# An attention and mixture-of-experts layer on one core: a shorter lead of the maxima, merged row copies, additions on GpSimd, and value products in two halves

**Trace summary.** How to read it: one execution, slowest core, us unless ns; L and a number is a source line. 1 busy time by engine, 2 the same in 40 slices (tenths; PEclk the granted TensorE clock), 3 DMA queues, 4 the chain that set the end, 5 groups by cost and what they waited for, 6 DMA issues and landing times. The chain is left out here.

```text
span 1003.3 us, 18763 instructions
## 1 busy us (share of the span) xinstructions
PE 955.4 (95%) x6840; PEld 363.7 (36%) x6840; DVE 868.6 (87%) x1905; ACT 705.0 (70%) x1390; POOL 254.9 (25%) x278
## 2 busy tenths in 40 slices
PE   3969999999999999999999999999999899999995
PEld 1112323323333323232323233232332256678764
DVE  5969999999898999999999989899999468917598
ACT  2047878788787888787878878787878765344466
POOL 4002031322313030303132231303011000066487
PEclk8579999999999999999999999999999989999998
DMA  5733536355454635353645545463501070411276
GB/s 162 208 74 118 118 118 138 122 113 153 125 138 110 150 122 118 117 118 117 138 129 106 159 123 140 112 147 118 107 24 33 2 213 2 179 42 46 89 236 201
DMA packets 105100, 119.99 MB, mean 120 GB/s; under 512 B 14320, under 2 KB 85360, under 8 KB 105008
## 3 DMA queue, kind: packets, MB, share of 16 engines
q1 hardware_dynamic: 101024, 110.51, 40.7%
q0 software_dynamic: 2480, 6.64, 2.7%
q10 hardware_dynamic: 1504, 1.64, 0.5%
HBM read 61.86 MB, written 56.10 MB: 118 GB/s over the span
## 5 line engine op out<-in xcount | busy, mean ns | idle before, releaser
L700 DVE TENSOR_REDUCE neg_max<-max_ps 128x1 f32<-128x512 f32 x1024 | 650.2, 679 | 59.8 <-PE max_ps L455 53.5
L585 ACT ACTIVATE probs<-ring_ps 128x512 f32<-128x512 f32 x1024 | 540.3, 602 | 150.3 <-PE ring_ps L473 150.1
L455 PE MATMUL max_ps<-k_main,q_main 64*128 64x512 bf16 x1024 | 379.0, 393 | 12.5 <-DMA q_main<-qk_rows 11.2
L473 PE MATMUL ring_ps<-q_tail,k_tail 64*128 64x512 bf16 x1024 | 318.1, 378 | 8.6 <-DMA q_tail<-max_part 8.6
L463 PE MATMUL ring_ps<-q_main,k_main 64*128 64x512 bf16 x1024 | 308.8, 381 | 1.7 <-ACT probs L585 1.2
L484 PE MATMUL pv_ps<-probs,v_ones 128*32 128x512 f32 x2048 | 272.8, 605 | 0.8 <-ACT probs L585 0.8
L463 PEld LDWEIGHTS ring_ps<-q_main,k_main 64*128 64x128 bf16 x1024 | 70.1, 94 | 270.9 <-ACT probs L585 223.8
L455 PEld LDWEIGHTS max_ps<-k_main,q_main 64*128 64x128 bf16 x1024 | 95.8, 94 | 134.0 <-DVE neg_max L700 80.3
L473 PEld LDWEIGHTS ring_ps<-q_tail,k_tail 64*128 64x128 bf16 x1024 | 95.1, 95 | 24.8 <-DMA q_tail<-max_part 9.2
L365 POOL TENSOR_TENSOR z_stage<-z,attn_out 128x512 f32<-128x512 f32 x15 | 19.4, 1295 | 296.9 <-issue 274.5
L484 PEld LDWEIGHTS pv_ps<-probs,v_ones 128*32 128x32 f32 x2048 | 40.3, 108 | 79.5 <-ACT probs L585 49.0
(11 more groups left out here) (188 smaller groups left out, 819.7 us busy)
## 6 DMA issues: line engine op xcount, KB each, us to landing
qk_rows<-part SPq DMA_DIRECT2D x93, 384.0 KB, 3.3
q_main<-qk_rows SPq DMA_DIRECT2D x62, 256.0 KB
k_main<-qk_rows SPq DMA_DIRECT2D x62, 256.0 KB
sum_rows<-zero_row SPq DMA_DIRECT2D x16, 512.0 KB, 3.4
x1T<-sum_rows SPq DMA_DIRECT2D x32, 256.0 KB, 3.5
x_rows<-z SPq DMA_DIRECT2D x16, 272.0 KB, 3.4
z<-in_L_attn_x SPq DMA_DIRECT2D x16, 256.0 KB, 8.5
xT<-in_xT POOLq DMA_DIRECT2D x15, 256.0 KB, 5.4
```

Of the source, the lines that this page charges most:

```text
L455: nc.tensor.matmul(max_ps[:, n % BANKS, :], q_main[c][rows, pair, t * P:(t + 1) * P], k_main[c][rows, pair, :], start=True, stop=True).the ...
L473: nc.tensor.matmul(exp_bank(b, n), k_tail[c][rows_of(j % 2), 2 * g + j // 2, t * P:(t + 1) * P], q_tail[c][rows_of(j % 2), 2 * g + j // 2, ...
L585: nc.scalar.activation(probs[u % 2][:, j, :], exp_bank(b, n), ACT.Exp, scale=SCALE).then_inc(exp_done, 1)
L700: nc.vector.tensor_reduce(neg_max[pair // HP][:, parity_of(slot), pair % HP, t:t + 1], max_ps[:, n % BANKS, :], AX.X, ALU.max, negate=True ...
```

**Old kernel.**

- Median of three runs: 1004.79 us
- The profiled execution's own time; its span: 1005.38 us; 1003.3 us
- Mean granted TensorE clock: 0.969 of full speed
- TensorE, busy: 955.4 us (95%)
- VectorE, busy: 868.6 us (87%)
- ScalarE, busy: 705.0 us (70%)
- GpSimd, busy: 254.9 us (25%)

**Task.**

```python
# x: (16, 512, 128) f32; 16 heads of 8; 8 experts of 320 slots, top 2 of 8
qkv = einsum('bse,ef->bsf', x, w_qkv)
attn = softmax(q @ k.T / sqrt(8), axis=-1)
x = layernorm(x + (attn @ v) @ w_out)
# feed-forward on all 8192 tokens
scores, experts = top_k(softmax(x @ Wr), 2)
y_fb = gelu(x @ fw1 + fb1) @ fw2 + fb2        # for tokens that overflow an expert
y_e = gelu(x[idx_e] @ W1[e] + b1[e]) @ W2[e] + b2[e]   # for each expert e
x = layernorm(x + sum of the two weighted y_e, or y_fb)
```

**Patch.** The lead of the maxima becomes 11 units, and side tasks from `max1` on move one unit later. The six row copies of a half become three, each into both groups of rows; the first of them are issued ahead of the loads for batch 1. In units with no side task, whose tile for the maxima is still to come and whose product doesn't begin an accumulation, the product with the values goes in two halves of 256 columns, one behind each chunk of scores. From unit 5 of the last batch on the ring has all seven banks. Four of the sixteen transposed chunks are made during the end of attention. At the end of the kernel GpSimd adds the two loaded rows of all 16 chunks, and normalises one tile of four per chunk where it did two; ScalarE normalises three.

```diff
-LEAD = 12
+LEAD = 11
+DEEP_UNIT = 5
+SOONER = 4
-    AT = {"norm1": 2, "outT": 3, "max1": 4, "proj": 6, "q": 7, "k": 9, "norm0": 10, "max0": 12, "v": 14}
+    AT = {"norm1": 2, "outT": 3, "max1": 5, "proj": 7, "q": 8, "k": 10, "norm0": 11, "max0": 13, "v": 15}
+    DEEP_FROM = len(RING) * (BATCH - 1) + exp_place[GROUP * DEEP_UNIT]
+    DEEP = [(DEEP_FROM + i) % RING_BANKS for i in range(RING_BANKS)] + list(range(RING_BANKS, RING_BANKS + BANKS))
+    def bank_no(n):
+        return n % RING_BANKS if n < DEEP_FROM else DEEP[(n - DEEP_FROM) % len(DEEP)]
...
-            for parity in range(2):
-                for n in range(PARTS):
-                    row = RG * parity + TAIL + n
-                    sp.dma_start(q_tail[c][row:row + 1, half * HP:(half + 1) * HP, :],
-                                 max_part[half][HP * ST * parity:HP * ST * (parity + 1), n, :]).then_inc(mrow_in[half], 16)
+            for n in range(PARTS):
+                row = TAIL + n
+                sp.dma_start(q_tail[c][row:row + RG + 1:RG, half * HP:(half + 1) * HP, :],
+                             max_part[half][:, n, :]).then_inc(mrow_in[half], 16)
...
+        rows(0, 0, 0)
         stack_load(sp, 1, 1, 0, (0, 1))
         stack_load(sp, 1, 1, 1, (0, 1))
-        rows(0, 0, 0)
...
-        def pv(b, v_slot, u):
+        def pv(b, v_slot, u, columns=slice(0, S)):
...
-                mm = nc.tensor.matmul(pv_ps[VW * j:VW * (j + 1), :], v_ones[v_slot][:, t, g * GROUP + j, :],
-                                      probs[u % 2][:, j, :], start=(u % HALF == 0), stop=(u % HALF == HALF - 1))
-            mm.then_inc(pv_done, 1)
+                mm = nc.tensor.matmul(pv_ps[VW * j:VW * (j + 1), columns], v_ones[v_slot][:, t, g * GROUP + j, :],
+                                      probs[u % 2][:, j, columns], start=(u % HALF == 0),
+                                      stop=(u % HALF == HALF - 1 and columns.stop == S))
+            if columns.stop == S:
+                mm.then_inc(pv_done, 1)
...
-            if pair == HP:
-                pe.wait_ge(misc_rd, PRO - 1)
-                t_max(0, 0, spare_bank)
+                if m == 2 * HP and i == 0:
+                    pe.wait_ge(misc_rd, PRO - 1)
+                    t_max(0, 0, spare_bank)
...
+                of = (b, c, u - 1) if u > 0 else (b - 1, 1 - c, UNITS - 1)
+                split = not task and ahead is not None and of[0] >= 0 and of[2] % HALF > 0
                 chunk(b, c, u, 0, ahead)
+                if split:
+                    pv(*of, slice(0, S // 2))
                 if task and not task.startswith("max"):
                     side_task(b, c, u, task)
                 chunk(b, c, u, 1, ahead)
...
-                if u > 0:
-                    pv(b, c, u - 1)
-                elif b > 0:
-                    pv(b - 1, 1 - c, UNITS - 1)
+                if split:
+                    pv(*of, slice(S // 2, S))
+                elif of[0] >= 0:
+                    pv(*of)
...
         pe.wait_ge(misc_rd, end)
+        sooner_T(0)
         t_norm(BATCH - 1, 1, spare_bank)
+        sooner_T(1)
         pe.wait_ge(misc_rd, end + 1)
         t_outT(1, spare_bank)
+        sooner_T(2)
         pe.wait_ge(misc_rd, end + 2)
         t_proj(spare_bank)
+        sooner_T(3)
...
-NORM_TILES = ST // 2
+NORM_TILES = ST - 1
...
-        add_second(0)
+        for k in range(*ROOTS[0]):
+            add_second(k)
         for j, (first, end) in enumerate(ROOTS):
-            if j + 1 < PAIRED:
-                add_second(j + 1)
+            if j + 1 < len(ROOTS):
+                add_second(ROOTS[j + 1][0])
             root(j, slice(first * ST, end * ST))
+            if j + 1 < len(ROOTS):
+                add_second(ROOTS[j + 1][0] + 1)
             if j > 0:
                 for k in range(*ROOTS[j - 1]):
                     normalise(k, j - 1)
...
-        for k in range(CHUNKS):
+        for k in range(SOONER, CHUNKS):
             chunk_T(k)
...
-            if k % 2 == 0 and k < 2 * PAIRED:
-                dve.wait_ge(second_added, k // 2 + 1)
-            else:
-                dve.wait_ge(sum_load[k % RING_LOADS], 32 * (k // RING_LOADS + 1))
-                step(vec.tensor_tensor(zb, zb, loaded(k, 1), ALU.add))
+            dve.wait_ge(second_added, k + 1)
             vec.tensor_tensor(zb, zb, loaded(k, 0), ALU.add).then_inc(sums_added, 1)
```

More of the change, by code:

```diff
@@ L37, with attention @@
 UNITS = NG * ST
+DEEP_UNIT = 5
+SOONER = 4
 EPS = 1e-5
 TWO_ONES = 1.0 + 0x3F80 / 2.0 ** 23
-def attention(nc, ctx, block, x_dram, wqkv_dram, wout_dram, xT_dram, ident, ident_dram, z, moments, rstd, attn_last, w_r, early_loads, choice_rows, zero):
+def attention(nc, ctx, block, x_dram, wqkv_dram, wout_dram, xT_dram, ident, ident_dram, z, moments, rstd, attn_last, w_r, early_loads, choice_rows, zero, x1T_sooner):
     def sb(name, shape, dt):
@@ L128, in attention @@
     rstd_done = sem("rstd_done")
+    first_normed = sem("first_normed")
+    sooner_wr = sem("sooner_wr")
+    sooner_rd = sem("sooner_rd")
     x_tok = x_dram.rearrange("b (t p) e -> b p t e", p=P)
-    AT = {"norm1": 2, "outT": 3, "max1": 4, "proj": 6, "q": 7, "k": 9, "norm0": 10, "max0": 12, "v": 14}
+    AT = {"norm1": 2, "outT": 3, "max1": 5, "proj": 7, "q": 8, "k": 10, "norm0": 11, "max0": 13, "v": 15}
     STATS, AGGREGATE = AT["k"], AT["v"]
@@ L145, in maxima_for @@
         if u < H - LEAD:
-            return b, c, (u + LEAD) // 2
+            return b, c, (u + LEAD) // 2, (u + LEAD) % 2 * 2
         if b < BATCH - 1:
-            return b + 1, 1 - c, (u - (H - LEAD)) // 2
+            return b + 1, 1 - c, (u + LEAD - H) // 2, (u + LEAD - H) % 2 * 2
         return None
@@ L164, in attention, with bank_at @@
     task_place = {i: p for p, (kind, i) in enumerate(RING) if kind == "misc"}
+    DEEP_FROM = len(RING) * (BATCH - 1) + exp_place[GROUP * DEEP_UNIT]
+    DEEP = [(DEEP_FROM + i) % RING_BANKS for i in range(RING_BANKS)] + list(range(RING_BANKS, RING_BANKS + BANKS))
+    def bank_no(n):
+        return n % RING_BANKS if n < DEEP_FROM else DEEP[(n - DEEP_FROM) % len(DEEP)]
+    def bank_at(b, place):
+        no = bank_no(len(RING) * b + place)
+        return ring_ps[:, no, :] if no < RING_BANKS else max_ps[:, no - RING_BANKS, :]
     def exp_bank(b, n):
-        return ring_ps[:, (len(RING) * b + exp_place[n]) % RING_BANKS, :]
+        return bank_at(b, exp_place[n])
     def task_bank(b, u):
-        return ring_ps[:, (len(RING) * b + task_place[u]) % RING_BANKS, :]
+        return bank_at(b, task_place[u])
+    spare_bank = ring_ps[:, SPARE_BANK, :]
     def first_bank(n):
         return ring_ps[:, (SPARE_BANK - n) % RING_BANKS, :]
-    spare_bank = ring_ps[:, SPARE_BANK, :]
     def last_in_bank(b, place):
[L179 to L183, removed]
+        n = len(RING) * b + place
+        for m in range(n - 1, max(n - 3 * len(DEEP), 0) - 1, -1):
+            of, (kind, i) = m // len(RING), RING[m % len(RING)]
+            if bank_no(m) == bank_no(n) and (kind == "exp" or has(TASK[i], of)):
                 return kind, of, i
-            place -= RING_BANKS
-        return None, 0, 0
+        return "max" if bank_no(n) >= RING_BANKS else None, 0, 0
     def before_bank(n):
@@ L400, in claim @@
                 pe.wait_ge(misc_rd, tasks_before(of, i) + 1)
+            elif kind == "max":
+                pe.wait_ge(max_done, TILES_B * BATCH)
             else:
@@ L470, in score_tail @@
             if u % (UNITS // 2) == 0 and j == 0:
-                pe.wait_ge(mrow_in[u // (UNITS // 2)], 96 * b + 96)
+                pe.wait_ge(mrow_in[u // (UNITS // 2)], 48 * b + 48)
             nc.tensor.matmul(exp_bank(b, n), k_tail[c][rows_of(j % 2), 2 * g + j // 2, t * P:(t + 1) * P],
                              q_tail[c][rows_of(j % 2), 2 * g + j // 2, :], start=False, stop=True).then_inc(scores_b, 1)
-        def pv(b, v_slot, u):
+        def pv(b, v_slot, u, columns=slice(0, S)):
             g, t = u // ST, u % ST
@@ L498, in _ @@
         pe.wait_ge(load_ident, 16)
-        for pair in range(LEAD // 2):
-            if pair == 0:
+        for m in range(LEAD):
+            if m == 0:
                 pe.wait_ge(first_in, 64)
-            elif pair == SOON:
+            elif m == 2 * SOON:
                 stacks_ready(0, 0, 0)
-            elif pair == HP:
+            elif m == 2 * HP:
                 stacks_ready(0, 0, 1)
-            for t in range(ST):
+            for i in range(2):
                 for slot in range(2):
-                    score_max(0, 0, pair, t, slot)
-            if pair == HP:
-                pe.wait_ge(misc_rd, PRO - 1)
-                t_max(0, 0, spare_bank)
+                    score_max(0, 0, m // 2, m % 2 * 2 + i, slot)
+                if m == 2 * HP and i == 0:
+                    pe.wait_ge(misc_rd, PRO - 1)
+                    t_max(0, 0, spare_bank)
         def chunk(b, c, u, i, ahead):
-            t = u % 2 * 2 + i
             score_exp(b, c, u, 2 * i)
             if ahead is not None:
```

(93 more changed lines are left out.)

**Forecast.** Four places, each with its own limit (VectorE's reductions pace the steady batches): 1004.8 - 8 - 3 - 3.5 - 3 + 6 = 993.3 us. Predicted 993 us, range 986 to 1000.

**Effect.** The edit cost 1.5% of the run time.

| | before | after |
|---|---|---|
| Median | 1004.47 us (4 runs) | 1020.71 us (4 runs, 1018.61 to 1022.01) |
| Ratio, 95% interval | | 1.0152 [1.0131, 1.0173] |
| Span of the profiled execution | 1003.3 us | 1016.8 us |
| TensorE, VectorE, ScalarE busy | 955.4, 868.6, 705.0 us | 966.1, 868.2, 718.8 us |
| GpSimd busy | 254.9 us | 261.9 us |

What follows compares the result with a forecast made beforehand.

Steps and rivals of the forecast that it cites:

- Steady batches: Batches between start and end: VectorE's reductions set the pace; split value products shorten gaps between tiles in 5 of 16 units: -3 us.
- a wait for exponentials: Batches: split products stall TensorE 0.3 us in 5 units of 15 batches (+22), total about 1012 us; chance of slower 0.04.
- End stage: Kernel end: VectorE loses 6.2 us of additions, but pairs wait behind GpSimd's root, 6.6 to 7.4 us each: +6 us.
- Start: Start of attention: TensorE idles 8.56 us for first rows of maxima; earlier maxima and three earlier copies save about 8 us.
- Last batch: Last batch: ScalarE, held by four banks, runs nearly without gaps over some 11 units with seven: -3.5 us.
- Head of the feed-forward: Feed-forward's head: four chunk transposes of about 1 us each leave it and fill TensorE gaps while attention ends: -3 us.

**Why the prediction was wrong.**

993 us were forecast, in 986 to 1000; 1020.7 were measured. The change has two separate causes of loss, of about 12 us each, and a third of 5. With the products with the values whole again the kernel takes 1009.3 us (11.4 back). With the two additions of a pair on one side of the root it takes 1008.5 us (12.2 back; the trace shows 10.8 of them in that stage). With both it takes 998.6, and with a lead of 12 besides 994.0. The 10.5 us that this is below the kernel before are, by its trace, 8.7 at the start and 3.7 in the last batch, less 0.2 in the batches between and 1.7 behind attention. That it is close to the 993 of the forecast is chance: the forecast had a gain in the steady batches and a loss at the end, and this kernel has neither.

**Steady batches, -3 forecast, +16 measured: the step that failed.** The prediction took VectorE for the limit of a batch, so that smaller gaps between its tiles would bring time, and named a wait for exponentials as the danger. No such wait showed: ahead of the products with the values TensorE waited 0.8 us for exponentials in the whole kernel, before and after. What the prediction left out is that TensorE was nearly as full as VectorE. In a plain unit (one without a side task) VectorE's four reductions set 2.50 us, and TensorE had about 2.40 us of work, an estimate from rows: twelve score products, two of which start together every 0.216 us (1.30), a handover of 0.10 from them to the product with the values, and 1.00 for that. Two halves take 0.57 each, and there are two handovers from score products to values: 2.64 us. So 0.24 us of new work on TensorE swallowed the slack of 0.10 and lengthened the unit by 0.14. Five such units and the lead, told next, make a batch 47.67 us long where it was 46.51. Splitting a product kept its arithmetic and added fixed cost; what that cost is inside TensorE, no run shows. On the kernel before, the halves alone, in six units per batch, brought 1019.6 us for 1003.8.

The Trainium skill, "TensorE: Matmul & The Clock Gate", section "Back-to-back issue gap", has 262 cycles for 256 columns and 518 for 512, for a matmul by itself at the full clock. By that, an estimate, the two halves of a product would cost as much as the whole within some ns; the score products agree with it, of which two start together every 0.216 us at 512 columns. The halves don't: 1.14 us against 1.00. The measurement decides.

**The lead, not in the sum at all.** A lead of 11 cost 0.45 us per batch. The first tile of maxima of a batch takes the same bank as the last of the batch before, made in the chunk of scores just ahead, so VectorE must have reduced that one. With a lead of 12 the last tiles are made in a unit with a side task, whose extra TensorE time lets VectorE catch up, and the first tile of the next batch starts 0.03 us behind the score product ahead of it. With 11 they are made in a unit without one, VectorE is behind, and it starts 0.47 us behind (both with whole products). With whole products the period is 46.96 us at a lead of 11 and 46.51 at 12, with all else the same.

**End stage, +6 forecast, +10.4 measured.** Here each pair of chunks was forecast to wait for its second addition on GpSimd, and that mechanism was right: the second addition stands behind the root, 2.10 + 1.26 us after the statistics. Pairs were forecast at 6.6 and 7.4 us and came at 7.7, 6.8, 6.8, and 7.5 three times. The sizes were off. The periods before were put at 4.7 to 6.3 us and were 4.6 to 6.8. The six forecast periods sum to 42 us against 33.9 before, which is +8, not the +7 that was written; and they came to 43.7. And the 1 us that the last chunks were to give back wasn't there; the stage behind the seventh pair got 0.6 us longer. The prediction saw that the place behind the root was the fault and still counted it as a small debit; with both additions ahead of the root the six periods take 33.4 us.

**Start, -8 forecast, -10.4 measured.** The copies of the maxima were to be issued earlier and be three instead of six. The first product with the rows of maxima began 11.4 us earlier (49.02 for 60.38), and 10.4 were left in batch 1, of which 1.7 are the shorter lead. The rest, 8.7 us, is the forecast term.

**Last batch, -3.5 forecast, -3.4 measured.** With seven banks for its tiles ScalarE was to run nearly without gaps. It was busy 18.98 of the 20 us from 780 on, where it had been 16.01. No run changed the banks alone.

**Head of the feed-forward, -3 forecast, -0.3 measured.** Four of sixteen chunk transposes were to leave this stage, at about 1 us each. The routing did begin 1.9 us earlier, counted from the first instruction of the stage (6.2 us for 8.1). VectorE had waited 2.10 us for the first logits (the router's products) and now didn't wait for them, so earlier logits could bring no more. The price was read in a slow stretch, too: a chunk's transposes took 1.1 us where the mean granted clock was 0.66, and 0.66 us in the change, where it was 1.00. Then the gain was given back by the clock. Busy time of TensorE and granted clock by stretch, after the change:

```profile
826.30:831.40 5.10, 1.26 (x3) 1.00 0.63 197
831.40:840.00 8.60, 8.59 (x47) 0.80 0.00 1
```

and before:

```profile
827.00:830.70 3.70, 2.40 (x6) 1.00 0.03 11
830.70:840.00 9.30, 9.07 (x56) 1.00 0.01 2
```

With four chunks fewer to transpose, TensorE runs out of work while VectorE still ranks the experts; it was busy 1.26 of 5.10 us, and in the stretch behind that the mean of the granted clock, which has the levels 1.2 and 2.4 GHz, is 0.80 where it was 1.00. The eighth round of ranks then begins 16.1 us after the first, where it was 14.5. That the clock costs this is shown by the other traces of kernels that have the same head. The one of the kernel with both additions ahead of the root kept the full clock behind nearly the same idle time:

```profile
826.30:831.40 5.10, 1.42 (x4) 1.00 0.57 183
831.40:840.00 8.60, 8.35 (x52) 1.00 0.01 2
```

There the rounds took 14.5 us, and the places of the experts' rows were known 2.1 us earlier than before the change, counted from the start of the stage. At a mean clock of 0.80 or 0.81 (four traces) they took 16.0 to 16.1, at 0.65 (one) 17.4. So the gain was there, and whether the clock takes it back differs from one execution to the next. The Trainium skill says in "TensorE: Matmul & The Clock Gate", section "What's actually happening", that the throttled state is the default and activity releases it; the trace of the change agrees, and the one with the full clock behind the same idle time doesn't show it.

**What to carry to other kernels.**

Before cutting an instruction into two to smooth the flow for another engine, compare the busy time of the engine that runs it within the unit, not over the kernel: TensorE had 0.10 us of slack in 2.50, and the 0.24 us that two pieces added made it the new limit. When an engine off the critical path gets more work, put what others wait for ahead of its long operation; the same instructions in another order made 12 us of difference here. And before a lead or an offset is changed by one, look at the place where the order of the buffers starts anew: which use of a buffer comes right behind which, and whether the engine that frees it has caught up there.

**What the runs showed of the hardware.**

A group of eight f32 products with the values held TensorE for 1.00 us with 512 columns and for 0.57 with 256, so a group carries about 0.14 us that don't depend on the columns (an estimate from these two). From the last pair of score products on 64 rows to such a group it is 0.31 us, where the next pair follows after 0.216: about 0.10 us more.

GpSimd's power of 128 x 8 values takes 2.10 us, more than its addition of 128 x 512 values at 1.26; VectorE's addition of the same size takes 0.69. The Trainium skill, "GPSIMD Engine Reference", section "Engine selection", puts such additions on VectorE as about twice as fast there; the trace agrees with 1.8. Yet with both additions ahead of the root GpSimd's slower additions didn't lengthen the stage (six periods in 33.4 us for 33.9 before).

With that order a small VectorE instruction on 128x8 values, begun while GpSimd's additions ran, took 0.86 us in place of 0.17 and ended within 0.04 us of them, in each of the last three pairs. Why isn't shown.
